# A graph kernel on one core: one gather step moved to SyncE, a lighter last large chunk, node sums in PSUM

**Trace summary.** The page is one execution under the profiler, slowest core; times in us unless marked ns, Lnnn a source line. Parts: engine busy times, 40 slices in busy tenths (PEclk is TensorE's granted clock), DMA queues, the critical chain, the costliest instruction groups (busy, mean ns, idle before and its releaser), DMA issues.

```text
span 3652.0 us, 44461 instructions
## 1 busy us (share of the span) xinstructions
PE 3135.8 (86%) x15667; PEld 2726.0 (75%) x15667; DVE 2686.7 (74%) x4897; ACT 1011.2 (28%) x590; POOL 2712.7 (74%) x2849
## 2 busy tenths in 40 slices
PE   5899999999999999993059999999999999999800
PEld 5788888888888888882048888888888888888700
DVE  6888888888888888885356767676767676766733
ACT  2122222222222222220123333333333333333200
POOL 7777777777777777774767777777777777777766
PEclk8999999999999999996579999999999999999955
DMA  3221212112121211212122323222232323232311
GB/s 97 44 64 42 65 42 65 42 43 65 42 65 42 65 42 42 65 41 58 34 62 60 100 60 95 63 83 76 71 88 60 99 60 99 60 99 42 89 35 42
DMA packets 122610, 229.06 MB, mean 63 GB/s; under 512 B 57243, under 2 KB 103824, under 8 KB 112961
## 3 DMA queue, kind: packets, MB, share of 16 engines
q0 software_dynamic: 90624, 69.78, 12.5%
q1 hardware_dynamic: 31746, 158.06, 11.8%
q10 hardware_dynamic: 190, 0.59, 0.1%
HBM read 139.14 MB, written 89.10 MB: 62 GB/s over the span
## 4 chain that ended last, share of the span: by engine, by line
POOL 39%; issue 13%; DMA 1%; DVE 1%; ACT 0%; POOLq 0%; DVEq 0%
POOL gath L631 33%; POOL rows_sb L700 6%; DVE scan L1022 0%; DMA gath<-x_rows,idx 0%; DMA rows_sb<-scan_rows,end_sb 0%; DMA scan_rows<-fix,fix_i 0%; DMA fix<-scan_rows,fix_i 0%; DVE scan L1014 0%; ACT gath L589 0%; DVE gath L1107 0%; DMA x_rows<-x_sb 0%; DMA scan_rows<-scan 0%; DMA idx<-src 0%; POOLq L101 0%; DVE rows_sb L1156 0%
## 5 line engine op out<-in xcount | busy, mean ns | idle before, releaser
L779 PE MATMUL ps_c<-table,node_wide 128*128 128x480 f32 (+1 forms) x13800 | 3008.6, 378 | 220.9 <-issue 160.3
L779 PEld LDWEIGHTS ps_c<-table,node_wide 128*128 128x128 f32 x13800 | 2582.6, 190 | 600.5 <-issue 166.1
L631 POOL DMA_INDIRECT gath<-c_rows,idx x1297 | 1229.1, 948 | 426.7 <-issue 394.3
L631 POOL DMA_INDIRECT gath<-x_rows,idx x1303 | 1230.0, 944 | 408.9 <-issue 396.5
L554 ACT ACTIVATE node_wide<-rows_sb 128x2560 fp32r<-128x2560 bf16 (+1 forms) x351 | 810.3, 2309 | 2203.8 <-DVE rows_sb L1047 2203.8
L1067 DVE TENSOR_TENSOR rows_sb<-ps_c,mask 128x960 f32<-128x960 f32 (+1 forms) x351 | 398.4, 1135 | 638.7 <-PE ps_c L779 620.6
L1022 DVE TENSOR_TENSOR_SCAN scan<-ps_t,scan,gath 128x64 f32<-128x64 f32 (+1 forms) x2496 | 610.4, 328 | 3.1 <-ACT gath L589 1.8
L1047 DVE TENSOR_TENSOR rows_sb<-ps_t,threshold 128x2560 bf16<-128x2560 int16 (+1 forms) x351 | 515.5, 1469 | 12.2
L1073 DVE TENSOR_REDUCE gath<-rows_sb 128x96 f32<-128x960 f32 (+1 forms) x351 | 398.8, 1136 | 12.1
L700 POOL DMA_INDIRECT rows_sb<-scan_rows,end_sb x196 | 211.8, 1081 | 62.0 <-issue 59.1
L976 DVE TENSOR_TENSOR hot_both<-ps_t,dst_lo 128x1024 bf16<-128x1024 f32 x208 | 252.1, 1212 | 1.7 <-PE ps_hist L766 1.7
(11 more groups left out here) (121 smaller groups left out, 400.9 us busy)
## 6 DMA issues: line engine op xcount, KB each, us to landing
scan_rows<-scan SPq DMA_DIRECT2D x50, 1536.0 KB
spread<-edge_attr SPq DMA_DIRECT2D x24, 1536.0 KB
gath<-x_rows,idx POOLq DMA_INDIRECT x1303
gath<-c_rows,idx POOLq DMA_INDIRECT x1297
srcs<-src_key SPq DMA_DIRECT2D x37, 448.0 KB, 4.3
srcs<-src_key SPq DMA_DIRECT2D x12, 416.0 KB, 4.3
rows_sb<-scan_rows,end_sb POOLq DMA_INDIRECT x196, 2.4
scan_rows<-scan SPq DMA_DIRECT2D x2, 888.0 KB
```

Source lines behind the costliest of these rows:

```text
L631: pool.indirect_dma_start(gath[:, slot, t * D:(t + 1) * D], None, table, bass.IndirectOffsetOnAxis(ap=idx[:, slot, t:t + 1], axis=0),).the ...
L779: mm = pe.matmul(made if R_OF[j] < R else acc[ring][:, g, :], node_wide[:, ring, j, g, :], table[:, part, j * W_ROW:j * W_ROW + R_OF[j] * ...
```

**Timings so far.**

| what | value |
|---|---|
| time, median of 3 | 3652.74 us (3649.7 to 3653.44) |
| profiled execution, its own time | 3653.82 us |
| its span | 3652.0 us |
| mean granted TensorE clock, share of full speed | 0.932 |
| TensorE busy | 3135.8 us, 86% |
| VectorE busy | 2686.7 us, 74% |
| GpSimd busy | 2712.7 us, 74% |
| ScalarE busy | 1011.2 us, 28% |
| chain that ended last: GpSimd gathers of source rows | 33.1% of the span |
| the same chain: "issue" | 13.0% |
| the same chain: GpSimd gathers of node rows | 5.7% |

**Computes.**

```python
phi_all = h @ phi_w.T + phi_b
diff = h[dst] - h[src]
e = diff @ theta_w.T + theta_b + phi_all[src]
out = segment_max(e, dst);  out = where(isneginf(out), 0.0, out)
x = layernorm(x + out)

m = relu(x[src] + edge_attr)
x = layernorm(x + (1.0 + eps[0]) * x + segment_sum(m, dst))
```

**Modification.** Three things change. In the 25th chunk of layer 0, TensorE makes 8 steps in place of 14, and GpSimd brings 56 in place of 50; the counting batches of that stretch are spread over the groups that are left. In the loop over pairs (pairs 1 to 11 of each layer) step 0 of the even chunk is no longer an indirect DMA of GpSimd: SyncE loads 128 byte offsets of rows, which were stored to DRAM at the start, into one partition, reads them 16 at a time into registers, and starts 128 transfers of one row of 192 bytes each. SyncE does this after the loads and the store of the even chunk and before those of the odd one; VectorE waits for the 128 rows ahead of that chunk's scan. In the node stage, ScalarE puts the residual term of a group into PSUM, VectorE keeps the sum, the mean's subtraction and the second part of the table there, and the groups are 20, 20, 20, 20, 10 and 8 nodes in place of 30, 30, 20, 10 and 8.

```diff
-    TAIL_BATCHES_OF = [[(), (0,), (1, 2), (3, 4), (5,), (6, 7), ()], [(), (8, 9), (10, 11), (12, 13)]]
+    TAIL_BATCHES_OF = [[(), (0, 1), (2, 3), (4, 5, 6, 7)], [(), (8, 9), (10, 11), (12, 13)]]
-    NODE_GROUPS = [30, 30, 20, 10, K - 90]
+    NODE_GROUPS = [20, 20, 20, 20, 10, K - 90]
-    TAIL_PICKED = [PICKED, 8]
+    TAIL_PICKED = [[8, 8], [PICKED, 8]]
+    AT_ONCE = 16
+    ROW_BYTES = 4 * D
+        node_ps = [ps_c[:, 2 * h * BANK:2 * h * BANK + GMAX * D].rearrange("p (k d) -> p k d", d=D) for h in range(2)]
+        has_ps = ps_t[0][:, 0:K]
...
+            def load_row_at(pair):
+                sp.dma_start(row_at[:, :], at_dram[bass.ds(pair * 2, 1), :]).then_inc(row_at_loaded, 16)
+            row_regs = [sp.alloc_register(f"row{k}") for k in range(AT_ONCE)]
+            def bring_rows(layer):
+                for i in range(0, P, AT_ONCE):
+                    sp.load(row_regs, row_at[0:1, i:i + AT_ONCE])
+                    for k in range(AT_ONCE):
+                        start = sp.snap(row_regs[k], min_val=0, max_val=(N - 1) * ROW_BYTES)
+                        sp.dma_start(gath[i + k:i + k + 1, 0, 0:D].bitcast(u8), row_bytes[layer][:, bass.ds(start, ROW_BYTES)])\
+                          .then_inc(rows_gathered[layer], 16)
...
                     load_idx(1, pair, slot, pair * (2 * T) + slot * T, T)
+                    if slot == 0:
+                        load_row_at(pair)
                     load_srcs(1, pair, slot)
+                    if slot == 0:
+                        sp.wait_ge(row_at_loaded, pair * 16 + 1 * 16 * (PAIRS - 1))
                     store(slot, pair * (2 * T) + (slot - 2) * T, T)
                     load_edges(slot, pair * (2 * T) + slot * T)
+                    if slot == 0:
+                        bring_rows(1)
...
             def norm_parts(layer):
+                def begin_group(g):
+                    k0, n = GROUP_AT[g], NODE_GROUPS[g]
+                    if g > 1:
+                        act.wait_ge(node_done, layer * len(NODE_GROUPS) + g - 1)
+                    if layer == 0:
+                        act.activation(node_ps[g % 2][:, 0:n, :], a_sb[:, k0:k0 + n, :], ACT.Copy)\
+                           .then_inc(node_begun, 1)
+                    else:
+                        act.activation(node_ps[g % 2][:, 0:n, :], x1_sb[:, k0:k0 + n, :], ACT.Copy, scale=eps1[:, 0:1])\
+                           .then_inc(node_begun, 1)
...
-                        gather(layer, pair, slot, T - picked_steps(layer, pair, slot))
+                        gather(layer, pair, slot, T - picked_steps(layer, pair, slot), t_first=1 - slot)
...
                 dve.wait_ge(gathered[slot], rows_done(1, pair, slot))
+                if slot == 0 and not isinstance(pair, int):
+                    dve.wait_ge(rows_gathered[1], pair * (16 * P))
...
-                        chained(dve.tensor_tensor(rows, rows, a_sb[:, k0:k0 + n, :], ALU.add))
-                        chained(dve.tensor_tensor(rows, rows, has, ALU.mult))
-                        chained(dve.tensor_tensor(rows, rows, x_sb[:, k0:k0 + n, :], ALU.add))
+                        chained(dve.tensor_tensor(made, rows, made, ALU.add))
+                        chained(dve.tensor_tensor(made, made, has, ALU.mult))
+                        chained(dve.tensor_tensor(made, made, x_sb[:, k0:k0 + n, :], ALU.add))
...
-                    dve.tensor_tensor(rows, rows, mean[:, 0:n].unsqueeze(2).to_broadcast([P, n, D]),
+                    dve.tensor_tensor(made, made, mean[:, 0:n].unsqueeze(2).to_broadcast([P, n, D]),
                                       ALU.subtract).then_inc(centred, 1)
```

More of the change, by code:

```diff
@@ L63, in gnn_resnorm @@
     PICKED_OF = [[PICKED, PICKED - 1], [PICKED, PICKED]]
-    TAIL_PICKED = [PICKED, 8]
-    TAIL_GROUPS = [-(-n // GROUP) for n in TAIL_PICKED]
+    TAIL_PICKED = [[8, 8], [PICKED, 8]]
+    TAIL_GROUPS = [[-(-n // GROUP) for n in of] for of in TAIL_PICKED]
     assert all(-(-n // GROUP) == GROUPS for of in PICKED_OF for n in of)
@@ L69, in gnn_resnorm @@
     KEY_HALF = PICKED * P // 2
-    LAYER_GROUPS = MAIN * GROUPS + TAIL_GROUPS[1]
+    LAYER_GROUPS = (MAIN - 1) * GROUPS + sum(TAIL_GROUPS[0])
     LAYER_PICKED = MAIN + 1
     ROUND = 12582912.0
+    AT_ONCE = 16
+    ROW_BYTES = 4 * D
     Q_STEPS = 10
@@ L96, in gnn_resnorm @@
     edge_last = edge_attr[(P - 1) * STEPS:E, :].rearrange("(p t) d -> p (t d)", p=1)
+    at_dram = nc.dram_tensor("row_starts", [MAIN, P], i32).ap()
+    row_bytes = [rows.bitcast(u8).rearrange("n b -> (n b)").unsqueeze(0) for rows in (c_dram, x1_dram)]
     key_all = bass.AP(tensor=key_dram.tensor, offset=0, ap=[[0, P], [1, KEY_ROWS * PICKED * P]])
@@ L188, in gnn_resnorm @@
         end_i = lane_i[0:HI, :]
+        row_at = sb("row_at", [1, P], i32)
+        at_src = hot_both[0:MAIN, 0:P].bitcast(i32)
+        at_made = hot_both[0:MAIN, P:2 * P].bitcast(i32)
         ps_t = [pb(f"ps_t{i}", [P, BANK]) for i in range(2)]
@@ L236, in gnn_resnorm @@
         edge_pad = sem("edge_pad")
+        at_src_loaded = sem("at_src_loaded")
+        starts_made = sem("starts_made")
+        starts_stored = sem("starts_stored")
+        row_at_loaded = sem("row_at_loaded")
+        rows_gathered = [sem(f"rows_gathered{of}") for of in range(2)]
         edge_moved = sem("edge_moved")
@@ L252, in gnn_resnorm @@
         centred = sem("centred")
+        node_begun = sem("node_begun")
+        node_done = sem("node_done")
+        has_kept = sem("has_kept")
+        scale_made = sem("scale_made")
         squared = sem("squared")
@@ L292, in rows_done @@
         def rows_done(layer, pair, slot):
-            rows_of = [TAIL[0] - TAIL_PICKED[0], TAIL[1] - TAIL_PICKED[1]] + TAIL[2:]
-            all_tail = sum(rows_of[slot::2])
+            rows_of = [[n - m for n, m in zip(TAIL, TAIL_PICKED[of] + [0, 0])] for of in range(2)]
+            all_tail = sum(rows_of[0][slot::2])
             pooled = [T - PICKED_OF[of][slot] for of in range(2)]
             first = [T if (of, slot) == (0, 0) else pooled[of] for of in range(2)]
-            main = [(PAIRS - 1) * pooled[of] for of in range(2)]
-            start = sum(first[of] + main[of] + all_tail for of in range(layer)) + first[layer] - (0 if slot else FROM_X)
+            main = [(PAIRS - 1) * (pooled[of] - (1 - slot)) for of in range(2)]
+            start = layer * (first[0] + main[0] + all_tail) + first[layer] - (0 if slot else FROM_X)
             j = tail_number(pair, slot)
             if j is not None:
-                return 16 * (start + main[layer] + sum(rows_of[slot:j + 1:2]))
-            return pair * (16 * pooled[layer]) + 16 * start
+                return 16 * (start + main[layer] + sum(rows_of[layer][slot:j + 1:2]))
+            if not isinstance(pair, int):
+                return pair * (16 * (pooled[layer] - (1 - slot))) + 16 * start
+            return 16 * (start + pair * (pooled[layer] - (1 - slot)))
         def picked_steps(layer, pair, slot):
@@ L308, in picked_steps @@
             if j is not None:
-                return TAIL_PICKED[j] if j < 2 else 0
+                return TAIL_PICKED[layer][j] if j < 2 else 0
             return 0 if (layer, slot) == (0, 0) and isinstance(pair, int) and pair == 0 else PICKED_OF[layer][slot]
@@ L320, in group_number, with side @@
         def group_number(layer, pair, slot):
-            return pair * (2 * GROUPS) + (layer * LAYER_GROUPS + (slot - 1 + layer) * GROUPS)
-        def side(layer, slot, i):
-            return (layer * LAYER_GROUPS + (slot - 1 + layer) * GROUPS + i) % 2
+            short = GROUPS - TAIL_GROUPS[layer][0] if tail_number(pair, slot) == 1 else 0
+            return pair * (2 * GROUPS) + (layer * LAYER_GROUPS + (slot - 1 + layer) * GROUPS - short)
+        def side(layer, pair, slot, i):
+            return (group_number(layer, pair if isinstance(pair, int) else 0, slot) + i) % 2
         def pe_round(layer, pair, slot):
@@ L336, in picked_from @@
         def picked_from(layer, pair, slot):
-            j = tail_number(pair, slot)
-            return (T if j is None else TAIL[j]) - picked_steps(layer, pair, slot)
+            return TAIL[1] - TAIL_PICKED[layer][1] if tail_number(pair, slot) == 1 else T - PICKED_OF[layer][slot]
         PIECES = T * D // BANK
@@ L361, in table_view, with rows_view @@
             return part[:, a * W_ROW:a * W_ROW + (b - a) * r * D].rearrange("p (j d q) -> p j q d", d=D, q=r)
-        def rows_view(rows, a, b, r):
-            return rows[:, a * R:a * R + (b - a) * r, :].rearrange("p (j q) d -> p j q d", q=r)
+        def rows_view(rows, a, b, r, start=0):
+            return rows[:, a * R - start:a * R - start + (b - a) * r, :].rearrange("p (j q) d -> p j q d", q=r)
         tail_chunks = [(PAIRS + j // 2, j % 2, t0, n) for j, (t0, n) in enumerate(zip(TAIL_AT, TAIL))]
@@ L414, in load_srcs @@
             def load_srcs(layer, pair, slot):
-                n = picked_steps(layer, pair, slot) * P
```

(86 more changed lines are left out.)

17 lines of the change are left out of this document (12 added, 5 removed).

**Predicted.** GpSimd was taken to bound the loop and node stages, TensorE and VectorE the end of layer 0. Gains of 20 + 15 + 13 = 48 us gave 3605 us, range 3585 to 3680 us; 0.67 faster, 0.07 same, 0.26 slower.

**Outcome.** Run time went down by 1.4%.

The kernel after takes 3601.2 us (median of 4, 3597.47 to 3606.46), the kernel before beside it 3653.09 us: a ratio of 0.9862, 95% interval 0.9847 to 0.9878. It is 1.4% faster; the forecast was 3605 us. The profiled execution took 3603.35 us, its span is 3601.6 us.

A forecast was written before the change was run, and what follows sets the result against it.

The forecast's parts named there:

- The loop: Loop over pairs: one GpSimd gather fewer per pair frees 1.25 us, at most 27 us over 22 pairs; 20 us counted.
- GpSimd paces all 22 pairs: Loop over pairs: GpSimd sets the pace, about 100 gathers at 1.25 us each filling a pair's 124.88 us.
- The slack of 4 us: Loop over pairs: TensorE, busy 120.82 of 124.88 us, has 4 us of slack letting GpSimd's freed 1.25 us be used, not fully.
- SyncE's turn: Even chunks: 128 rows hold SyncE about 69 us, about 9 us remain for eight register loads; expected to fit, barely.
- 83 us until GpSimd needs the odd chunk's indices: Loop, SyncE: from starting an even chunk at 2704.51 us to GpSimd's need of the odd chunk's indices near 2788 us.
- a turn past 90 us: Loop, SyncE: register work or a filled queue delays odd indices, pairs grow about 4 us, about 3710 us; slower given 0.26.
- The last large chunk of layer 0: End of layer 0: 120 matmuls fewer save 26 us of TensorE; VectorE, busy 51.84 of 60 us, limits the gain to 15 us.
- The node stages: Node stages: GpSimd's row gathers bind, slowed by VectorE's work in SBUF; sums in PSUM give 13 us back.
- the 29 us that the gathers lost: Node stages: 196 row gathers take 1.081 us each against 0.935 us in the loop, 29 us in all.

**Why the total was right and two of its terms were not.**

The change took the kernel from 3653.1 to 3601.2 us, and 3605 us had been forecast. The main cause is the node stage: with its change alone the kernel took 3629.65 us, 23.5 us less, as GpSimd's gathers of node rows, no longer held up by VectorE, took 185.0 us in place of 211.8. Then comes TensorE's shorter last large chunk in layer 0, 18.7 us; last, the gather step moved to SyncE, 9.7 us. The forecast had the terms the other way round, 13, 15 and 20 us. That the total came out within 4 us was luck: an error of 10 us down and one of 10 us up cancelled.

**The loop (forecast 20 us, measured 9.7).** The step that failed was that GpSimd paces all 22 pairs. It rested on one pair of layer 1 that took 124.88 us, just what 100 gathers at 1.25 us need. That pair lies among the last five. The windows view of the kernel before over nine pairs of layer 0, then five early and five late pairs of layer 1:

```profile
core 0: us, PE busy (x) PEld busy (x) DVE busy (x) ACT busy (x) POOL busy (x), PEclk, DMA share, GB/s
373.08:1524.24 1151.16, 1125.96 (x6013) 983.44 (x6012) 993.19 (x1693) 286.04 (x126) 870.21 (x923) 0.98 0.22 52
1962.58:2580.82 618.24, 600.00 (x2801) 520.05 (x2800) 435.83 (x841) 223.97 (x140) 467.38 (x496) 1.00 0.28 79
2704.51:3328.14 623.63, 601.70 (x2801) 519.22 (x2800) 436.63 (x841) 225.91 (x140) 471.32 (x500) 1.00 0.28 78
```

A pair takes 1151.16 / 9 = 127.9 us in layer 0, 618.24 / 5 = 123.65 us early in layer 1 and 623.63 / 5 = 124.7 us late. GpSimd began its gathers for a pair of layer 1 every 124.9 us, in the first pairs (1991.74 us, 2116.64 us) as in the last (3115.59 us, 3240.44 us). So in layer 1 it was too slow by 1.2 us a pair from the start, but lived on a lead, and set the pace only when that was used up. The waits of the late pairs have a line (total, times, longest) that those of the early pairs lack:

```profile
DVE gath L1107 <- DMA gath<-x_rows,idx: 19.5, 10, 2.3
```

Only there does VectorE wait for GpSimd's rows, at every chunk. In layer 0, where a pair has 101 gathers, these need 126.1 us at the same rate, less than a pair took. The chain of waits showed GpSimd through all of it because GpSimd never waited within the loops, neither when it caught up nor when it fell behind. The kernel after, over the same stretches:

```profile
374.40:1525.62 1151.22, 1125.51 (x6013) 983.11 (x6012) 992.77 (x1693) 285.94 (x126) 870.34 (x922) 0.98 0.23 52
1931.50:2549.67 618.17, 599.94 (x2802) 519.99 (x2800) 435.68 (x841) 223.99 (x140) 467.29 (x496) 1.00 0.29 79
2673.35:3291.61 618.26, 599.80 (x2801) 519.91 (x2800) 435.59 (x841) 223.99 (x140) 467.34 (x496) 1.00 0.29 79
```

Layer 0 did not change; late pairs of layer 1 fell to the pace of early ones. In the changed kernel with the gather of step 0 given back to GpSimd, and nothing else, the time was 3610.94 us, and late pairs were back at 624.06 / 5 = 124.8 us; GpSimd's gathers of source rows again held 33.5% of the span in the chain of waits, for a cost of 9.7 us. With GpSimd relieved of ten further gathers a pair, the kernel took 3602.27 us and a pair 123.66 us. So one gather fewer was just enough: 99 at 1.249 us are 123.6 us, and what is taken beyond that gains nothing. The pace left is, by the chain of waits, that of TensorE, busy for 600 of 618 us, with VectorE's steps between its groups; no run shortened these. The slack of 4 us that the forecast saw in TensorE was not there to be had: pairs stayed at 123.65 us, 1.1 us under the late pairs.

**SyncE's turn (forecast: about 69 us for its 128 issues and 9 us for register loads, barely in time).** That it fits was right; it fitted with more room than counted. The 128 rows took 59.64 us, 0.47 us each with their register work, and the turn from the even chunk's indices to the odd one's 66.7 us. The forecast counted 83 us until GpSimd needs the odd chunk's indices, as it took GpSimd to begin the even chunk at 2726.20 us in the kernel before. The first gather of that pair, the 701st of layer 1, starts at 2740.97 us, and 50 gathers on it is near 2803 us, so there were 99 us. In the kernel after, the odd chunk's indices that SyncE asked for at 2492.70 us were needed near 2518 us. With or without the rows, nine pairs of layer 0 take 1151.2 us, so they delay nothing that paces. What the forecast feared, a turn past 90 us with the odd chunk's indices late, did not come, neither from register loads nor from the store and edge load ahead of the rows.

**The last large chunk of layer 0 (forecast 15 us, measured 18.7).** Right in mechanism. TensorE was busy for all of 60 us there before and for 54.19 us after; six steps fewer are 26 us of TensorE, and 18.7 us of them came through. VectorE, busy for 56.23 of the 60 us, is the fuller engine there after; that it keeps back the rest was not tested. TensorE's mean granted clock in this stretch was 0.94 of full speed, 1.00 before; what that took of the 26 us was not separated. GpSimd's six further gathers did not show: from 1525 to 1710 us it still waited 19.5 us for indices (30.0 us before), and its last gather of source rows in layer 0 ended 15.2 us earlier in the profiled runs.

**The node stages (forecast 13 us, measured 23.5).** The mechanism was right, VectorE's work in SBUF slowed GpSimd's gathers; the size was not. The forecast took about half of the 29 us that the gathers lost against those in the loop. These it had read as 0.935 us long, a busy sum over a count; the page before gives 0.944 to 0.948 us, so the loss was about 27 us. The change gave it all back: the 196 gathers took 185.0 us, 0.944 us each, in place of 211.8 us, and 23.5 us of these 26.8 us came through. The timeline of the kernel before shows single gathers (start, length) beside VectorE's instructions:

```profile
1756.99 1.66 DVE L1145 TENSOR_TENSOR rows_sb<-rows_sb,spread 128x1440 f32<-128x1440 f32 x1 [41.37 <-DMA rows_sb<-scan_rows,end_sb]
1757.07 2.39 POOL L700 DMA_INDIRECT rows_sb<-scan_rows,end_sb  x1 [0.30 <-issue]
...
1762.07 1.65 DVE L1154 TENSOR_REDUCE mean<-rows_sb 128x30 f32<-128x1440 f32 x1
1763.16 0.95 POOL L700 DMA_INDIRECT rows_sb<-scan_rows,end_sb  x1 [0.31 <-issue]
...
1764.15 1.66 DVE L1156 TENSOR_TENSOR rows_sb<-rows_sb,mean 128x1440 f32<-128x1440 f32 x1
1764.41 2.21 POOL L700 DMA_INDIRECT rows_sb<-scan_rows,end_sb  x1 [0.30 <-issue]
```

Both long gathers begin inside a tensor_tensor with two inputs in SBUF and end 0.81 us after that instruction ends (1758.65 to 1759.46 us, 1765.81 to 1766.62 us), as if they waited for it and then did most of their 0.94 us; all 29 gathers over 1 us in the two node stages end 0.81 to 0.83 us after such an instruction. One that begins inside a tensor_reduce, with one input, takes 0.95 us as ever. In the kernel after, the same sum has one input in PSUM:

```profile
1754.00 0.94 POOL L772 DMA_INDIRECT rows_sb<-scan_rows,end_sb  x1 [0.30 <-issue]
1754.07 1.16 DVE L1227 TENSOR_TENSOR ps_c<-rows_sb,ps_c 128x960 f32<-128x960 f32 x1 [10.17 <-DMA rows_sb<-scan_rows,end_sb]
1755.25 0.94 POOL L772 DMA_INDIRECT rows_sb<-scan_rows,end_sb  x1 [0.30 <-issue]
1755.26 1.17 DVE L1228 TENSOR_TENSOR ps_c<-ps_c,has_sb 128x960 f32<-128x960 f32 x1
1756.46 1.17 DVE L1229 TENSOR_TENSOR ps_c<-ps_c,x_sb 128x960 f32<-128x960 f32 x1
1756.49 0.94 POOL L772 DMA_INDIRECT rows_sb<-scan_rows,end_sb  x1 [0.30 <-issue]
```

The second part of the table, made from one input in PSUM and one in SBUF, does not hold up a gather that begins 0.71 us into that instruction either:

```profile
1742.05 1.85 DVE L950 TENSOR_TENSOR table<-ps_c,table 128x960 fp32r<-128x960 f32 x1 [0.83 <-ACT table L580]
1742.76 0.94 POOL L772 DMA_INDIRECT rows_sb<-scan_rows,end_sb  x1 [0.30 <-issue]
```

The Trainium skill, SBUF — State Buffer, "Who interferes with whom", says that "a DVE instruction with two SBUF inputs contends with a GpSimd instruction that reads SBUF". This trace agrees: 2.39 us beside two SBUF inputs, 0.94 us beside one. The same section of the Trainium skill reports a probe in which tensor_tensor did not stall DMA. GpSimd's indirect DMAs here, which take their row numbers from SBUF, did stall; the measurement decides.

The six smaller groups do part of the work by themselves: with only the groups changed and the sums left in SBUF, the kernel took 3639.56 us, 13.6 us less, and the gathers 197.9 us in place of 211.8. The instructions became 1.16 us long in place of 1.66, and 13 gathers took over 1 us, where 29 had before. Its timeline shows which are caught:

```profile
1746.10 1.21 DVE L1146 TENSOR_TENSOR rows_sb<-rows_sb,has_sb 128x960 f32<-128x960 f32 x1
1746.12 0.94 POOL L700 DMA_INDIRECT rows_sb<-scan_rows,end_sb  x1 [0.30 <-issue]
...
1769.74 1.16 DVE L1145 TENSOR_TENSOR rows_sb<-rows_sb,spread 128x960 f32<-128x960 f32 x1 [13.70 <-DMA rows_sb<-scan_rows,end_sb]
1769.84 1.87 POOL L700 DMA_INDIRECT rows_sb<-scan_rows,end_sb  x1 [0.30 <-issue]
...
1780.66 1.87 DVE L875 TENSOR_TENSOR table<-x_sb,table 128x960 fp32r<-128x960 f32 x1
1780.79 2.56 POOL L700 DMA_INDIRECT rows_sb<-scan_rows,end_sb  x1 [0.30 <-issue]
```

Two inputs in SBUF do not always hold a gather up. Six gathers of this run that begin 0.02 to 0.04 us into such an instruction take 0.94 us, and there it is the instruction that grows, from 1.16 to between 1.21 and 1.23 us; one that begins 0.10 us into it takes 1.87 us. Four gathers beside the making of the table's second part, here from two inputs in SBUF, take 2.12 to 2.57 us; they are 6.0 of the 12.9 us by which this run's gathers exceed 185.0 us. With the rest of the new node stage as well (sums and the second part's input in PSUM, the residual put there by ScalarE, which saves VectorE one instruction a group in layer 1), the kernel took 3629.65 us, and the gathers 185.0 us, none of them over 1 us. So of the 23.5 us, 13.6 come from group size alone and 9.9 more with PSUM and what came with it; PSUM at the old group size was not tried, nor ScalarE's part by itself.

**What to carry to other kernels.**

An engine that never waits can hold the whole chain without setting the pace: before pricing work taken from it, compare what an iteration needs of it with what iterations take, early and late, since an engine with a lead binds only when the lead is gone. Where GpSimd gathers by index as here, VectorE's two-input instructions beside it should have one input in PSUM, or else be short. And sum a forecast's terms only with a check of each against its own stretch; here two errors of 10 us hid behind a good total.

**What the runs showed of the hardware.**

SyncE can issue single-row transfers with register addresses every 0.47 us for 128 in a row, faster than the 0.54 us between the starts of its different loads and stores in the loop of the kernel before. A caught gather's length followed the end of VectorE's instruction: with three of 1.66 us back to back the first took 2.39 us and the next two 1.39 us, while with instructions of 1.16 us back to back in one group of nodes only the first was caught, with 1.87 us, and in another none, where VectorE's instructions took 1.21 us. This looks as if the one that came first, by some hundredths of a microsecond, held up the other; no run varied this on its own.
